# Gated layer of a vision tower: its tables built earlier, its exchange without DMAs, its statistics in two parts

**Profiler page.** One profiled execution on the slowest core, in us unless ns is written; L12 is line 12 of the kernel. 1 busy time (PEld: TensorE's weight loads), 2 busy tenths in 40 slices (PEclk: granted clock), 3 DMA queues, 4 the chain that ended last, 5 costly groups with the idle time before them and its releaser, 6 DMA issues. The chain is left out here.

```text
span 1223.6 us, 20753 instructions
## 1 busy us (share of the span) xinstructions
PE 955.8 (78%) x7684; PEld 704.0 (58%) x7684; DVE 639.4 (52%) x1202; ACT 447.3 (37%) x791; POOL 185.0 (15%) x265
## 2 busy tenths in 40 slices
PE   1049668864999993899997488888888772999997
PEld 1049646651444442799996244555455441999996
DVE  7976436566999965334431434443434336334331
ACT  1036333336888853232232123333333230332231
POOL 1500000000000000222222212122222101122221
PEclk9569969986999997899999678878898585999999
DMA  1000060000110109111110900000000019011110
GB/s 44 0 1 0 0 220 1 0 0 5 36 69 34 69 35 376 69 40 34 31 33 9 395 18 1 1 1 0 0 0 0 2 62 374 23 35 33 36 30 6
DMA packets 18976, 64.89 MB, mean 53 GB/s; under 512 B 6141, under 2 KB 10495, under 8 KB 13920
## 3 DMA queue, kind: packets, MB, share of 16 engines
q1 hardware_dynamic: 14112, 49.31, 10.7%
q0 software_dynamic: 4512, 10.46, 3.0%
q10 hardware_dynamic: 288, 4.26, 0.8%
HBM read 55.39 MB, written 10.45 MB: 54 GB/s over the span
## 5 line engine op out<-in xcount | busy, mean ns | idle before, releaser
L984 PE MATMUL gatec_s_ps<-gatec_e,gatec_diag 64*64 64x512 f32 x1024 | 119.2, 604 | 22.2 <-DVE gatec_diag L896 22.2
L947 ACT ACTIVATE gatec_e<-gatec_e 128x2048 f32<-128x2048 f32 x64 | 120.1, 1908 | 23.9 <-DVE gatec_e L888 23.4
L1427 ACT ACTIVATE moe1c_hid<-moe1c_h_ps,moe1c_wa 128x128 f32<-128x128 f32 x192 | 54.8, 368 | 141.2 <-PE moe1c_h_ps L1518 141.2
L1427 ACT ACTIVATE moe0c_hid<-moe0c_h_ps,moe0c_wa 128x128 f32<-128x128 f32 x184 | 52.5, 368 | 131.6 <-PE moe0c_h_ps L1518 131.6
L454 PE MATMUL s4b_prod<-s4b_vd,s4b_cw 128*64 128x64 f32 x1024 | 61.0, 227 | 50.0 <-DVE s4b_cw L419 50.0
L1758 DVE TENSOR_REDUCE attn_qk<-attn_s_ps 128x4 f32<-128x512 f32 x64 | 58.4, 954 | 72.4 <-PE attn_s_ps L1935 72.1
L1518 PEld LDWEIGHTS moe1c_h_ps<-moe1c_xt,moe1c_wa 128*128 128x128 f32 x768 | 90.8, 194 | 2.9 <-issue 1.8
L1518 PE MATMUL moe1c_h_ps<-moe1c_xt,moe1c_wa 128*128 128x128 f32 x768 | 91.2, 278 | 1.2 <-DVE moe1c_xt L1372 1.2
L454 PEld LDWEIGHTS s4b_prod<-s4b_vd,s4b_cw 128*64 128x64 f32 x1024 | 60.9, 142 | 50.4 <-ACT s4b_vd L430 50.4
L1518 PEld LDWEIGHTS moe0c_h_ps<-moe0c_xt,moe0c_wa 128*128 128x128 f32 x736 | 87.5, 195 | 2.9 <-issue 1.8
L1518 PE MATMUL moe0c_h_ps<-moe0c_xt,moe0c_wa 128*128 128x128 f32 x736 | 87.9, 279 | 1.2 <-DVE moe0c_xt L1372 1.2
(11 more groups left out here) (425 smaller groups left out, 1588.4 us busy)
## 6 DMA issues: line engine op xcount, KB each, us to landing
tower_w_all<-f_w SPq DMA_DIRECT2D x9, 1028.0 KB, 17.1
moe_w_all<-f_w SPq DMA_DIRECT2D x9, 1024.0 KB, 22.8
moe_w_all<-f_w SPq DMA_DIRECT2D x8, 1028.0 KB, 13.1
room<-f_w SPq DMA_DIRECT2D x8, 1024.0 KB, 4.8
rows<-tower_h ACTq DMA_DIRECT2D x2, 2080.0 KB, 12.8
gate_ab<-a_neg SPq DMA_DIRECT2D x1, 4096.0 KB, 12.9
tower_h<-h_mid SPq DMA_DIRECT2D x1, 1536.0 KB, 8.9
moe_b_all<-f_b SPq DMA_DIRECT2D x1, 1152.0 KB, 6.9
```

Source lines behind the costliest of these rows:

```text
L947: nc.scalar.activation(part, part, ACT.Exp).then_inc(e_ready, 1)
L984: last = mm(s_ps[par][to, r, cols], lhs[of], rhs[of, cols], start=start, stop=stop)
L1427: nc.scalar.activation(hid[:, par, m], h_ps[par][:, m], gelu, bias=wa[:, par, DC * FF + m:DC * FF + m + 1]).then_inc(hid_ready, 1)
```

**Starting point.**

| what | value |
|---|---|
| median of 3 runs | 1221.87 us (1218.36 to 1228.99) |
| profiled execution, its time | 1225.76 us |
| its span | 1223.6 us |
| mean granted TensorE clock | 0.871 |
| PE busy | 955.8 us (78%) |
| DVE busy | 639.4 us (52%) |
| ACT busy | 447.3 us (37%) |
| POOL busy | 185.0 us (15%) |

**Reference program.**

```python
xz = x @ W_in                                  # x: layer-normed rows, W_in 256 x 1024
xc, z = jnp.split(xz, 2, axis=-1)
xc = silu(causal_conv4(xc, conv_w))
xc = layernorm(xc, ln_gamma, ln_beta)
xp = xc @ W_xproj                              # 512 x 33
delta = jnp.clip(softplus(xp[..., :1]), 1e-06, 10.0)
Bm, Cm = xp[..., 1:17], xp[..., 17:]
A = -jnp.clip(softplus(A_param), 0.1, 10.0)    # 512 x 16
decay = jnp.clip(jnp.exp(delta[..., None] * A[None, None]), 1e-06, 1.0)
y = xc * jnp.einsum('bsn,bsin->bsi', Bm * Cm, decay) + xc * D
return y * silu(z) @ W_out
```

**Change tried.** The small tables of the gated layer (softplus of A, scaled weights, column sums) are made in `s4a`, on ScalarE, GpSimd and TensorE. The block of row statistics goes; its work is done at the start of `gatea`, for 4 tiles ahead of the first batch and for 12 tiles between the second `front` and the first `back`. The block `gateb` goes; its work stands at the start of `gatec`, the softplus of delta has two activations instead of three, the column of delta is made first, and the halves are exchanged by products with the identity on TensorE. In attention the rows come first on their queue in parts of 2 and 14 tiles, and ScalarE's queue loads the weights.

```diff
+                    act.wait_ge(a_steps, 2)
+                    nc.scalar.activation(t1[:], t1[:], ACT.Exp).then_inc(a_steps, 1)
+                    act.wait_ge(a_steps, 3)
+                    nc.scalar.activation(t1[:], t1[:], ACT.Ln, bias=1.0).then_inc(a_steps, 1)
+                    act.wait_ge(gate_small, 80)
+                    for m in range(IC):
+                        nc.scalar.activation(gwx[:, m], wx[:, m], ACT.Copy, scale=gb[:, 0, m:m + 1]).then_inc(gate_loaded, 1)
+                    act.wait_ge(sums_made, 1)
+                    nc.scalar.copy(c1c0[:], r_ps[:, :, 0:XP]).then_inc(gate_loaded, 1)
...
-            mean, rstd = row_stats(nc, ctx2, "ln0", h)
+            rows_six, (r_sum, r_diff, r_var, r_root, mean, rstd), var_ready, root_ready = stats_tables(nc, ctx2, "ln0")
+            PARTS = (slice(0, 2 * TPB), slice(2 * TPB, NT))
...
+                    def root(n):
+                        act.wait_ge(var_ready, n + 1)
+                        nc.scalar.activation(r_root[:, PARTS[n]], r_var[:, PARTS[n]], ACT.Sqrt).then_inc(root_ready, 1)
+
+                    root(0)
...
-                    pipelined3(act, NB, front, back, late)
+                    pipelined3(act, NB, front, back, late, between=lambda: root(1))
...
+                    def variance(n):
+                        s = PARTS[n]
+                        for t in range(s.start, s.stop):
+                            v.bn_stats(rows_six[:, t], h[:, t]).then_inc(chain, one())
...
+                        v.tensor_tensor(r_var[:, s], r_var[:, s], r_diff[:, s], ALU.add).then_inc(var_ready, 1)
+
+                    def scale(n):
+                        s = PARTS[n]
+                        dve.wait_ge(root_ready, n + 1)
+                        v.reciprocal(rstd[:, s], r_root[:, s]).then_inc(chain, one())
...
+                    variance(0)
+                    scale(0)
+                    dve.wait_ge(cleared, 2)
...
+                    def rest():
+                        variance(1)
+                        scale(1)
+
+                    pipelined3(dve, NB, front, back, late, between=rest)
```

`pipelined3` calls `between` after `front(1)` and before `back(0)`. At the start of `gatec`:

```diff
+                    stats_finish(nc, dve, inner, DI, chain, one, total)
+                    dve.wait_ge(gate_loaded, IC + 1)
...
+                    facts(slice(0, 1))
+                    v.tensor_scalar(sp1, xp[:, :, 0], -1.0, None, op0=ALU.mult).then_inc(chain, one())
+                    settled()
+                    v.tensor_tensor(sp1, sp1, xp[:, :, 0], ALU.min).then_inc(soft, 1)
+                    facts(slice(1, XP))
+                    v.tensor_tensor(bc[:, 0], xp[:, :, 1:1 + NA], xp[:, :, 1 + NA:], ALU.mult).then_inc(own_half, 1)
+                    dve.wait_ge(soft, 3)
...
-                    staged(dve, 1, step, 2)
+                    args(0, 0, 0)
+                    dve.wait_ge(halves_turned, 2)
+                    v.tensor_copy(delta[:, 1], swap_ps[:, NT * NA:NT * NA + NT]).then_inc(halves_ready, 1)
+                    v.tensor_copy(bc[:, 1].rearrange("p t n -> p (t n)"), swap_ps[:, 0:NT * NA]).then_inc(halves_ready, 1)
+                    dve.wait_ge(halves_ready, 2)
+                    args(0, 0, 1)
+                    factors(0, 0)
+                    args(0, 0, 2)
+                    args(0, 0, 3)
+                    dve.wait_ge(rows_loaded, 64)
+                    staged(dve, 0, step, 2)
...
+                    for n, (cols, of) in enumerate((
+                            (slice(0, NT * NA), bc[:, 0].rearrange("p t n -> p (t n)")), (slice(NT * NA, NT * NA + NT), delta[:, 0]))):
+                        pe.wait_ge(own_half, n + 1)
+                        for k in range(2):
+                            last = mm(swap_ps[k * H:(k + 1) * H, cols], ident[:, (1 - k) * H:(2 - k) * H], of, start=True, stop=True)
+                        last.then_inc(halves_turned, 1)
```

And in attention:

```diff
-        PARTS = (slice(0, 4), slice(4, NT))
+        PARTS = (slice(0, TPB), slice(TPB, NT))
...
-                sp.dma_start(wqkv[:], w_qkv.rearrange("(c p) n -> p c n", p=P)).then_inc(loaded, 16)
-                sp.dma_start(wo[:], w_o.rearrange("(c p) n -> p c n", p=P)).then_inc(loaded, 16)
-                sp.dma_start(table[:], rope.rearrange("f (k p) d -> p f k d", p=P)).then_inc(loaded, 16)
...
+                act.dma_start(wqkv[:], w_qkv.rearrange("(c p) n -> p c n", p=P)).then_inc(loaded, 16)
+                act.dma_start(wo[:], w_o.rearrange("(c p) n -> p c n", p=P)).then_inc(loaded, 16)
+                act.dma_start(table[:], rope.rearrange("f (k p) d -> p f k d", p=P)).then_inc(loaded, 16)
                 root(0)
```

More of the change, by code:

```diff
@@ L103, in pipelined, with pipelined3 @@
     back(last, last % 2, last // 2)
-def pipelined3(eng, items, front, back, late, late_first=False):
+def pipelined3(eng, items, front, back, late, late_first=False, between=lambda: None):
     def three(t, par, turn, more=True):
@@ L119, in pipelined3 @@
     front(1, 1, 0)
+    between()
     back(0, 0, 0)
@@ L183, with s4_kernel @@
 CB = NB * NHI
-def s4_kernel(nc, h, ident, log_dt, inv_a, a_imag, b_ri, x):
+def s4_kernel(nc, h, ident, log_dt, inv_a, a_imag, b_ri, x, gate_early, gate_sources):
     with ExitStack() as ctx:
@@ L233, in s4_kernel @@
             squared = sem("squared")
+            ap_, wx, gwx, taps, gb, c1c0, gate_small, gate_loaded, a_stored = gate_early
+            t1 = sb("t1", [P, DI * NA // P])
+            top = sb("top", [P, DI * NA // P])
+            gbs = sb("gbs", [P, 2, IC, P])
+            r_ps = ps("r_ps", [P, 2, 64])
+            a_steps, a_made, gb_spread, sums_made = (sem(n) for n in ("a_steps", "a_made", "gb_spread", "sums_made"))
             def double(eng, e, made, one, total, a, b, re, im_, m, k):
@@ L259, in _ @@
                     sp.dma_start(xt[:], x.rearrange("c (g k) n r -> g c (k n) r", k=2)).then_inc(loaded[1], 16)
+                    a_param, w_x, conv_w, gamma_col, beta_col, a_neg = gate_sources
+                    sp.dma_start(ap_[:], a_param).then_inc(gate_small, 16)
+                    sp.dma_start(wx[:], w_x.rearrange("(c p) n -> p c n", p=P)).then_inc(gate_small, 16)
+                    sp.dma_start(taps[:], conv_w.rearrange("(c p) o k -> p c (o k)", p=P)).then_inc(gate_small, 16)
+                    sp.dma_start(gb[:, 0, :], gamma_col).then_inc(gate_small, 16)
+                    sp.dma_start(gb[:, 1, :], beta_col).then_inc(gate_small, 16)
+                    sp.wait_ge(a_made, 1)
+                    sp.dma_start(a_neg.rearrange("(p c) -> p c", p=P), ap_[:]).then_inc(a_stored, 16)
                 @block.scalar
                 def _(act):
+                    act.wait_ge(a_steps, 2)
[7 more added lines that the diff above has]
+                    nc.scalar.copy(c1c0[:], r_ps[:, :, 0:XP]).then_inc(gate_loaded, 1)
                     act.wait_ge(turned, 2)
@@ L275, in _ @@
                             nc.gpsimd.memset(half[k * NS:(k + 1) * NS, k, r:r + 1], sign).then_inc(masked, 1)
+                    pool.wait_ge(masked, 5)
+                    pool.wait_ge(gate_small, 80)
+                    nc.gpsimd.tensor_scalar(t1[:], ap_[:], 0.0, -2.0, op0=ALU.max, op1=ALU.mult).then_inc(a_steps, 1)
+                    for k in range(2):
+                        nc.gpsimd.tensor_copy(gbs[:, k], spread(gb[:, k, :], 2, P)).then_inc(gb_spread, 1)
+                    nc.gpsimd.tensor_scalar(top[:], ap_[:], 0.0, None, op0=ALU.max).then_inc(gb_spread, 1)
+                    pool.wait_ge(a_steps, 1)
+                    nc.gpsimd.tensor_tensor(t1[:], t1[:], ap_[:], ALU.add).then_inc(a_steps, 1)
                     one, total = counting(5)
@@ L282, in _ @@
                     pool.wait_ge(masked, total())
+                    pool.wait_ge(gb_spread, 3)
+                    pool.wait_ge(a_steps, 4)
+                    nc.gpsimd.tensor_tensor(ap_[:], top[:], t1[:], ALU.add).then_inc(gb_spread, 1)
+                    pool.wait_ge(gb_spread, 4)
+                    nc.gpsimd.tensor_scalar(ap_[:], ap_[:], 0.1, 10.0, op0=ALU.max, op1=ALU.min).then_inc(gb_spread, 1)
+                    pool.wait_ge(gb_spread, 5)
+                    nc.gpsimd.tensor_scalar(ap_[:], ap_[:], -1.0, None, op0=ALU.mult).then_inc(a_made, 1)
                     pool.wait_ge(squared, 1)
@@ L288, in _ @@
                 def _(pe):
+                    pe.wait_ge(gate_small, 80)
+                    pe.wait_ge(gb_spread, 2)
+                    for k in range(2):
+                        for m in range(IC):
+                            last = nc.tensor.matmul(r_ps[:, k, 0:XP], gbs[:, k, m], wx[:, m], start=m == 0, stop=m == IC - 1)
+                    last.then_inc(sums_made, 1)
                     pe.wait_ge(da_ready, 2)
@@ L510, in stats_finish, with gated_layer @@
     dve.wait_ge(made, total())
[L513 to L538, removed]
+def gated_layer(nc, h, ident, w_in, gamma, beta, d_param, w_out, a_neg, room, y, gate_early, next_w2, next_w2_all,
+                next_w2_loaded):
     H = P // 2
@@ L550, in gated_layer @@
```

(131 more changed lines are left out.)

**After the run.** The kernel now needs 0.53% more time.

| | before | changed |
|---|---|---|
| median | 1222.16 us (20 runs, 1216.97 to 1228.99) | 1228.3 us (20 runs, 1221.25 to 1232.67) |
| ratio to before, 95% interval | | 1.0053 [1.0037, 1.0069] |
| profiled execution's span | 1223.6 us | 1225.0 us |
| its granted TensorE clock | 0.871 | 0.889 |

The change costs half a per cent, about 6 us, where 19 us less were forecast.

A forecast was written before the change was run, and what follows sets the result against it. TensorE sets the pace over most of the span, but serial chains bound three hand-overs where it idles; 8.5 + 7.3 + 3 - 0.3 = 18.5 us saved, so 1203 us, between 1195 and 1211 in 8 cases of 10.

The forecast's parts named there:

- The step that failed: Attention: two tiles instead of four, loaded ahead of the weights, bring normalising from 682.52 to about 678.4; 3 us kept.
- The state sum's hand-over: Hand-over into the gated layer's state sum: without DMAs, block end and one table load, exponentials near 286; 7.3 us kept.
- The first hand-over: Hand-over into the gated layer: normalising near 149, convolution held to 166 by the second part's square root; 8.5 us kept.
- Tables beside the state space stage: Beside the state space stage: added table work on engines that idle there for over 20 us; 0.3 us lost.
- The forecast rival: Whole run: less idle rests TensorE less, mean granted clock falls from 0.871 to 0.85, about 23 us lost, time 1226.

**Why the prediction was wrong.**

- **Main cause of the measured outcome: the rope table's DMA.** Attention's first normalising waits not only for its rows but for all three weight loads (`dve.wait_ge(loaded, 48)`). Before, they stood first on SyncE's queue, and the 32 KB table landed in 5.0 us. The change issues it last on ScalarE's queue, at 665.3 us, while nine loads of 1028 KB are issued on SyncE's (from 661.7 us on); it lands 24.8 us later, and VectorE waits 21.98 us for it. With the three loads alone put back in front, the kernel took 1210.8 us (ratio 0.9907 [0.9872, 0.9941]); with attention's part alone put into the old kernel, 1238.1 us (1.0147 [1.0082, 1.0212]).

- **The step that failed.** The prediction said that attention would have its rows earlier, that GpSimd's mask would then hold normalising at 678.4, and that 3 us would be kept. It followed the rows and the mask and put no price on the third input, the weights, which the same instruction waits for. In the kernel before they cost nothing, since they stood ahead of the bulk (the nine loads of the next experts' weights). The 3 us forecast as saved were 15 to 17 us lost. Nor do the runs show 3 us from the smaller first part (2 tiles of rows instead of 4) itself: with the weights back in front, the first normalising came 1.6 us sooner after the block's start than before (9.4 against 10.95 us), and that of batch 1 only 0.3 us sooner (32.8 against 33.1).

- **Less the queue than what runs beside it.** With the loads left on ScalarE's queue and the bulk held until they had landed, the table took 7.8 us and the kernel 1212.3 us. The Trainium skill, page "DMA: Bandwidth & Descriptors", section "Queues, rings and completion order", says that each DMA engine goes round the queues that have work, a packet at a time. The trace agrees that both queues moved at once, and does not show the turns themselves: the 768 KB load on ScalarE's queue landed in 14.1 us beside the bulk and in 9.6 us with the bulk held. Of the table's 24.8 us the last 9.3 came after the loads ahead of it on its queue had landed; why 32 KB took that long then stays open. The same page, section "Issuing engines are not separate DMA queues", says that a second issuing engine saves only issue time. The trace agrees for SyncE, which issued the rows at the block's start instead of 2.5 us into it (674.08 less 671.57). But ScalarE was busy for 4.4 us with issuing the three weight loads (661.35 to 665.78).

- **The state sum's hand-over: right.** Forecast 7.3 us from the exchange through TensorE and the merged block. From the last statistics of the pass to the first sums it took 13.9 us after and 20.8 before (282.15 less 268.25, and 293.37 less 272.53): 6.9 us saved.

- **The first hand-over: mechanism right, size too large.** Forecast 8.5 us from normalising earlier, with the first convolution held by the second part's square root. That convolution did start 8.7 us earlier (165.80 against 174.48), held as foreseen. But then TensorE idled 5.95 us, its granted clock fell during this idle from 1.00 to 0.50 (2.4 to 1.2 GHz) and stayed there from about 171 to 184 us, where the old kernel had 1.00 over the same work, and the convolution of batch 2 started only 4.2 us earlier (192.56 against 196.80). From the pass's first statistics to it that is 47.2 us against 51.8, so 4.6 us saved. Another execution of the same code had the clock back at about 180 us and took 43.9 us, which is 7.9 us saved, so this term depends on the execution. The prediction carried the gain of one instruction through the pass as if TensorE's speed did not depend on its idle. With ScalarE's square root taken one batch earlier, the idle was 0.47 us, the clock 1.00 from 166 to 200 us, this stretch 37.3 us, and the kernel with the weights in front went from 1210.8 to 1203.5 us (ratios to before 0.9907 [0.9872, 0.9941] and 0.9833 [0.978, 0.9886], which just overlap).

- **Tables beside the state space stage: small, as forecast, but not always as small.** The small tables of the gated layer were moved there, and 0.3 us were forecast as lost. The row statistics behind it start 0.36 us later (145.33 against 144.97). In executions of other kernels with the same change up to there they start at 145.57, 146.02 and 146.25. The last two had a mean granted clock of 0.82 over the first 144 us, as the kernel before had; the changed kernel and the one at 145.57 had 1.00. At the same clock these executions lose 1.0 to 1.3 us.

- **The forecast rival did not happen as told.** It was a lower mean clock over the whole run, 0.85. The 20 runs of the changed kernel had 0.867 to 0.896, median 0.875, and the 15 runs of the kernel before that stood beside the experiments 0.871 to 0.895, median 0.878. The two profiled executions, 0.871 and 0.889, both lie within this spread and show no rise. The clock did take some 4 us, but in one stretch of 13 us and beside new idle, not because idle had gone.

In sum: for the gated layer and its tables 15.5 us were forecast (8.5 + 7.3 - 0.3), and 11.2 came between the two profiled executions (4.6 + 6.9 - 0.4, rounded). Executions of the same code start attention up to 5 us apart (655.6, 660.8 and 661.0 us with the gated layer changed, 668.4 and 671.6 without), so 11.2 is one pair's figure; the medians give 9.8 (1238.1 less 1228.3) and 12.0 (1222.9 less 1210.8). For attention 3 us were forecast as saved, and the trace shows 16.9 lost: batch 1 is normalised 50.0 us after the block's start instead of 33.1. The medians give 15.2 and 17.5 (1228.3 less the 1210.8 us of the kernel with the weights in front). Since 10.8 us of the gain are left at attention's start, batch 1 is normalised 6.0 us later than before (710.73 against 704.69), and the medians lie 6.1 us apart.

**What to carry to other kernels.**

Before a load moves to another place or queue, list every wait of its first consumer, and for each load in that list what else is in flight when it is issued: a small table belongs ahead of a bulk prefetch, or the prefetch waits for it. When work is split into a first part and a rest, look where each engine in the rest's chain stands in its own program order; a square root of 0.2 us behind another batch's copies cost a convolution 4 us and TensorE half its clock for 13 us. A change made of several parts is measured part by part: here one part worth 12 us lay hidden under another that lost more.

**What the runs showed of the hardware that was not expected.**

- A 32 KB load took 4.8 to 5.1 us to land when issued ahead of the bulk, 7.8 us behind 1 MB on its own queue with the bulk held, and 24.8 and 25.1 us behind the same 1 MB with 9.25 MB beside it on another queue.
- The first load that ScalarE issued in attention took 3.30, 3.05 and 2.98 us to issue in three kernels, the last with no bulk beside it; the same load took 0.38 us from SyncE. In the changed kernel ScalarE's table load for the square root came behind its three loads, 5.1 us after the block's start (665.81 less 660.76), instead of 0.6 us.
- In three executions TensorE idled 5.94 or 5.95 us in a busy stretch. Its granted clock went from 1.00 to 0.50 during the idle, stayed there for 10 to 14 us, and sixteen products took 3.62 us instead of 1.97. With 0.47 us of idle there it stayed at 1.00.
